# Two units of self-attention from fp32 heads, their maxima subtracted through a spare row

### What is the reference?

```python
x = x + tanh(g_xattn[0]) * L0_xattn(layernorm(x), ctx)     # similarity attention
x = x + tanh(g_ffn[0])   * L0_ffn(layernorm(x))            # mixture of 8 experts
x = x + tanh(g_xattn[1]) * L1_xattn(layernorm(x), ctx)     # self-, cross-attention, feed-forward
x = x + tanh(g_ffn[1])   * L1_ffn(layernorm(x))            # mixture of 24 experts

# in L1_xattn: B=2, 512 rows, H=128, 16 heads of 8
q = heads(nx @ W_sq + b_sq); k = heads(nx @ W_sk + b_sk); v = heads(nx @ W_sv + b_sv)
s = einsum('bhqd,bhkd->bhqk', q, k) * 8 ** -0.5
p = softmax(s, axis=-1)
so = merge(einsum('bhqk,bhkd->bhqd', p, v)) @ W_so + b_so
```

### Which lines change?

Units 0 and 1 are computed wholly from the fp32 keys and masked queries, two heads at a time. All 32 row tiles of these units are fp32 products in 16 pairs; VectorE writes the maxima into a column that, once transposed on TensorE, lies on partition 3 of each head's group of 32 rows. VectorE subtracts the transposed maxima from that row of the masked queries, and a copy of the keys (`kmax`) has ones there, so the score product itself subtracts the maximum. The order on TensorE puts a pair of score products beside a pair of row tiles of the other two heads. No packed parts of the first two head groups of batch 0 are loaded, the exps of these units go by halves (all four key tiles of two heads, then of the other two), separate `less_max` products remain in steps 8 and 9, and row tiles of unit 2 begin in step 4.

```diff
-LEAD_BANK = (4, 6, 0, 4, 6, 0, 4, 6, 4, 4, 6)
-DIRECT_STEPS = 2
-BY_ROWS = (0, 1, 4, 5)
-RING = (4, 5, 7)
+DIRECT = 2
+SPARE = 3
+PAIRS = [(u, half, t) for u in range(DIRECT) for half in range(2) for t in range(TB)]
+PAIR_BANK = (4, 6, 0, 4, 6, 4, 6, 4, 4, 4, 4, 4, 4, 6, 4, 6)
+LESS_BANK = ((1, 0), (6, 7), (7, 5), (4, 6))
+LEAD = MU * DIRECT
+BY_ROWS = (TB * DIRECT, TB * DIRECT + 1)
+RING = (7, 4, 5)
...
-        tiles_of = [0, 6, 6, 6, 5, 5, 5, 5] + [4] * (TB * UNITS - 7)
+        tiles_of = [0, 0, 0, 0, 5, 5, 5, 5, 5, 5, 5, 5] + [4] * (TB * UNITS - 11)
...
-            load_packed(0, 1)
-            load_packed(0, 0)
             load_packed(0, 2)
+            load_packed(0, 3)
...
+            s.activation(tmp8[0:1, 0:1], ident[0:1, 0:1], ACT.Exp)
+            evac_projection(0, 0, 3)
...
+            s.activation(kmax, kf[:, 0:SEQ], ACT.Identity, bias=hmask[:, 0, SPARE:SPARE + 1],
+                         scale=keep[:, 0:1]).then_inc(act_made, 1)
...
-            s.activation(tmp8[0:1, 0:1], ident[0:1, 0:1], ACT.Exp)
...
+            def pair_max(k):
+
+                u, half, t = PAIRS[k]
+                at, first = PAIR_BANK[k], 64 * half + SPARE
                 dve.wait_ge(s1_mm, k + 1)
-                v.tensor_reduce(mcol[:, u, :].rearrange("p (h t) -> p h t", t=TB)[:, 2 * pair:2 * pair + 2, t],
-                                ps[:, at:at + 2, :], AX.X, ALU.max).then_inc(s1_max, 1)
+                v.tensor_reduce(maxof[half][:, t, first:first + 33:32], ps[:, at:at + 2, :], AX.X, ALU.max).then_inc(s1_max, 1)
+
+            def less_max_of(u, half):
+
+                rows, n = slice(64 * half, 64 * half + 64), 2 * u + half
+                for part, cols in enumerate((slice(0, 3 * P), slice(3 * P, SEQ))):
+                    dve.wait_ge(max_tp, 2 * n + part + 1)
+                    ins = v.tensor_tensor(qmask[u][rows, cols], qmask[u][rows, cols], ps[rows, LESS_BANK[n][part], cols], ALU.subtract)
+                ins.then_inc(vc_ready, 1)
...
+            def pair_of_tiles(k):
+
+                u, half, t = PAIRS[k]
+                same_bank = [i for i in range(k) if PAIR_BANK[i] == PAIR_BANK[k]]
+                if same_bank:
+                    pe.wait_ge(s1_max, same_bank[-1] + 1)
+                for h in (2 * half, 2 * half + 1):
+                    rows = slice(32 * h, 32 * h + 32)
+                    ins = m.matmul(bank(PAIR_BANK[k] + h % 2), qmask[u][rows, t * P:(t + 1) * P], kf[rows, 0:SEQ],
+                                   start=True, stop=True)
+                ins.then_inc(s1_mm, 1)
+
+            def turn_maxima(u, half, tiles):
+                n = 2 * u + half
+                pe.wait_ge(s1_max, TB * n + tiles[-1] + 1)
+                for t in tiles:
+                    ins = tp(ps[:, LESS_BANK[n][t // 3], t * P:(t + 1) * P], maxof[half][:, t, :], P)
+                ins.then_inc(max_tp, 1)
+
+            def direct_scores(u, kt, half):
+
+                e = exp_at(TB * u + kt, half)
+                if kt == 0:
+                    pe.wait_ge(vc_ready, 4 + 2 * u + half + 1)
+                if e >= 2:
+                    pe.wait_ge(s2_exp, e - 1)
+                for j in range(2):
+                    h = 2 * half + j
+                    rows = slice(32 * h, 32 * h + 32)
+                    ins = m.matmul(bank(2 * (e % 2) + j), kmax[rows, kt * P:(kt + 1) * P], qmask[u][rows, :], start=True, stop=True)
+                ins.then_inc(s2_mm, 1)
...
+            for k in range(4):
+                pair_of_tiles(k)
+            project_values(0, 3)
...
+            turn_maxima(0, 0, range(3))
+            pair_of_tiles(4)
+            turn_maxima(0, 0, [3])
...
+            direct_scores(0, 0, 0)
+            pair_of_tiles(5)
...
+            direct_scores(0, 1, 0)
+            pair_of_tiles(6)
+            direct_scores(0, 2, 0)
+            pair_of_tiles(7)
+            turn_maxima(0, 1, range(3))
+            direct_scores(0, 3, 0)
+            turn_maxima(0, 1, [3])
+            direct_scores(0, 0, 1)
+            pair_of_tiles(8)
+            direct_scores(0, 1, 1)
+            pair_of_tiles(9)
+            values(0)
+            project_heads(1, 1, 7)
...
+            for kt in range(TB):
+                st = TB + kt
+                n, end = first_tile[st], first_tile[st + 1]
+                row_tiles(n, n + 1)
+                direct_scores(1, kt, 1)
+                row_tiles(n + 1, n + 3)
+                if kt:
+                    values(st - 1)
+                row_tiles(n + 3, end)
```

More of the change, by code:

```diff
@@ L44 @@
 UNITS = B * HG
-LEAD_BANK = (4, 6, 0, 4, 6, 0, 4, 6, 4, 4, 6)
-LEAD_PAIRS = len(LEAD_BANK)
-LEAD = 2 * LEAD_PAIRS
-DIRECT_STEPS = 2
-MAX_SENT = [0, 4] + [4 * u - 2 for u in range(2, UNITS)]
-BY_ROWS = (0, 1, 4, 5)
-RING = (4, 5, 7)
+DIRECT = 2
[4 more added lines that the diff above has]
+LEAD = MU * DIRECT
+MAX_SENT = [None] * DIRECT + [TB * DIRECT] + [4 * u - 1 for u in range(DIRECT + 1, UNITS)]
+BY_ROWS = (TB * DIRECT, TB * DIRECT + 1)
+RING = (7, 4, 5)
 KQ, KM = 72, 75
@@ L133, in flamingo_kernel @@
         K9 = r1(8192, 8192).bitcast(BF16).rearrange("p (b h t) -> p b h t", b=B, h=NH)
-        probs = [r1(16384 + 1024 * i, 1024) for i in range(4)]
+        probs = [r1(16384 + 1024 * i, 1024) for i in range(4)] + [r1(8192 + 1024 * i, 1024) for i in range(2)]
         qparts = r1(20480, 1536).bitcast(BF16).rearrange("p (i t) -> p i t", i=3)
@@ L139, in flamingo_kernel @@
         krest = R0[:, 0:512]
-        qmask = [R0[:, 512 + 512 * u:1024 + 512 * u] for u in range(2)]
+        qmask = [R0[:, 512 + 512 * u:1024 + 512 * u] for u in range(DIRECT)]
+        kmax = r1(0, 512)
+        maxof = [r1(512 + 512 * half, 512).rearrange("p (t c) -> p t c", t=TB) for half in range(2)]
         qcT = r1(16384 + 2048, 1024)
@@ L353, in flamingo_kernel, with exp_at, probs_of @@
         K_0, Q_0, MASK_1, V_0, K_1, Q_1, V_1 = range(1, 8)
-        tiles_of = [0, 6, 6, 6, 5, 5, 5, 5] + [4] * (TB * UNITS - 7)
+        tiles_of = [0, 0, 0, 0, 5, 5, 5, 5, 5, 5, 5, 5] + [4] * (TB * UNITS - 11)
         first_tile = [min(LEAD + sum(tiles_of[:st]), MU * UNITS) for st in range(TB * UNITS + 2)]
-        early_max_step = {3: 1}
         max_step = {}
[L363 to L367, removed]
+        for u in range(DIRECT + 1, UNITS):
+            max_step[TB * u - 2] = u
+        def exp_at(st, half):
+            if st < TB * DIRECT:
+                return 2 * TB * (st // TB) + TB * half + st % TB
+            return 2 * st + half
+        def probs_of(st, half):
+            if st < TB * DIRECT:
+                return probs[TB + st % 2 if half else st % TB]
+            return probs[(2 * st + half) % 4]
+        tiles_maxed = lambda n: len(PAIRS) + n - LEAD + 1
+        turned = lambda u: 4 * DIRECT + u - DIRECT + 1
         ring_order = []
         for st in range(TB * UNITS + 1):
[L371 to L374, removed]
+            if st == TB * DIRECT:
+                ring_order.append(("max", DIRECT))
+            ring_order += [("row", n) for n in range(first_tile[st], min(first_tile[st] + 3, first_tile[st + 1]))]
             if st in max_step:
                 ring_order.append(("max", max_step[st]))
-            if st % TB == 2 and st >= 6:
+            if st % TB == 2 and st >= TB * DIRECT:
                 ring_order.append(("out", st // TB - 1))
@@ L453, in load_packed @@
                 sp.wait_ge(part_wr[b], 16 * 2 * HG)
-                if b:
-                    sp.wait_ge(ld_qk[hg], 16 * 6 * b)
+                if b and hg >= DIRECT:
+                    sp.wait_ge(ld_qk[hg], 16 * 6)
                 for i in range(3):
@@ L474, in _ @@
             store_parts(1, q_d, qparts)
-            load_packed(0, 3)
             load_packed(1, 0)
@@ L592, in split_maxima @@
             def split_maxima(u):
-                pool.wait_ge(s1_max, maxima_through(MU * (u + 1) - 1))
-                if u:
-                    pool.wait_ge(max_tp, u)
+                pool.wait_ge(s1_max, tiles_maxed(MU * (u + 1) - 1))
+                if u > DIRECT:
+                    pool.wait_ge(max_tp, turned(u - 1))
                 me.link(g.tensor_copy(mparts[:, 0, :], mcol[:, u, :]))
@@ L599, in split_maxima @@
                 g.tensor_tensor(mparts[:, 2, :], mrest[:, :], mparts[:, 1, :], ALU.subtract).then_inc(max_parts, 1)
+            for half in range(2):
+                ins = g.memset(maxof[half], 0.0)
+            ins.then_inc(kbd_ready, 1)
             first_rest_of(kf, krest, kparts, 0, K_0)
@@ L608, in _ @@
             third_part(kf[:, SEQ:N], kparts, 1, 3).then_inc(parts_ready, 1)
-            split_maxima(0)
             third_part(qf[:, SEQ:N], qparts, 1, 4).then_inc(parts_ready, 1)
             value_bias(1, V_1)
-            for u in range(1, UNITS):
+            for u in range(DIRECT, UNITS):
                 split_maxima(u)
@@ L829, in evac_oT, with exp_pair @@
                 s.copy(oT[u % 2], bank(6)).then_inc(oT_ready, 1)
[L831 to L834, removed]
```

(176 more changed lines are left out.)

60 lines of the change are left out of this document (25 added, 35 removed).

### What does the profiler show before the change?

One profiled execution on the slowest core, in us unless ns is written; L12 is line 12 of the kernel. 1 busy time (PEld: TensorE's weight loads), 2 busy tenths in 40 slices (PEclk: granted clock), 3 DMA queues, 4 the chain that ended last, 5 costly groups with the idle time before them and its releaser, 6 DMA issues.

```text
span 422.4 us, 7201 instructions
## 1 busy us (share of the span) xinstructions
PE 376.0 (89%) x2733; PEld 215.6 (51%) x2740; DVE 262.4 (62%) x666; ACT 209.4 (50%) x338; POOL 114.5 (27%) x157
## 2 busy tenths in 40 slices
PE   8899799799889989999998899986997899999970
PEld 2776449684333232323332576544574424677860
DVE  5528853232885879898824786626369677673327
ACT  4223312220664557677787496654735544655300
POOL 4210378752272063000000000020000046651342
PEclk9859599999999999999999999998999998889995
DMA  4499612314044552000000000003999677331232
GB/s 118 116 132 310 224 51 80 98 38 121 6 114 142 156 127 68 0 2 3 3 1 2 0 0 2 1 2 138 392 310 290 219 250 247 99 105 39 52 92 62
DMA packets 33727, 44.48 MB, mean 105 GB/s; under 512 B 4162, under 2 KB 19530, under 8 KB 33692
## 3 DMA queue, kind: packets, MB, share of 16 engines
q1 hardware_dynamic: 30596, 36.89, 30.0%
q0 software_dynamic: 2688, 7.02, 5.9%
q10 hardware_dynamic: 408, 0.10, 0.1%
HBM read 31.67 MB, written 12.21 MB: 104 GB/s over the span
## 4 chain that ended last, share of the span: by engine, by line
PE 51%; DVE 12%; DMA 6%; ACT 6%; issue 4%; POOL 3%; SPq 0%; POOLq 0%; DVEq 0%; ACTq 0%
PE ps L1821 6%; PE ps L1537 6%; PE ps L2136 6%; PE ps L1751 6%; PE ps L1802 5%; PE ps L2165 3%; PE ps L1942 2%; PE ps L1995 2%; PE ps L2086 2%; PE ps L1706 2%; PE ps L1951 2%; PE ps L1692 2%; DMA R<-h_d,srow 1%; ACT R L880 1%; POOL R L666 1%
## 5 line engine op out<-in xcount | busy, mean ns | idle before, releaser
L841 ACT ACTIVATE R<-ps 128x1024 f32<-128x1024 f32 x64 | 62.9, 1022 | 28.9 <-PE ps L1802 19.7
L1347 DVE TENSOR_REDUCE early<-ps 128x1 f32<-128x512 f32 x106 | 66.7, 685 | 8.4 <-PE ps L1751 8.0
L1537 PE MATMUL ps<-ident,R 128*77 128x128 f32 (+1 forms) x216 | 33.0, 287 | 7.2 <-DMA R<-disp_d 2.8
L1537 PEld LDWEIGHTS ps<-ident,R 128*77 128x77 f32 (+1 forms) x216 | 24.8, 148 | 26.4 <-issue 9.9
L1751 PE MATMUL ps<-R 72*128 72x512 bf16 x106 | 35.6, 382 | 0.7 <-DVE early L1347 0.6
L655 POOL DMA_INDIRECT R<-h_d,srow x16 | 16.7, 1046 | 71.8 <-DMA h_d<-ff 64.8
L1802 PE MATMUL ps<-R 75*128 75x512 bf16 (+1 forms) x120 | 34.8, 379 | 0.1
L1821 PE MATMUL ps<-R,vaug 128*9 128x512 f32 x256 | 33.5, 595 | 0.6 <-ACT R L841 0.6
L1541 PE MATMUL ps<-early,ones_b 128*128 128x512 bf16 x102 | 27.0, 415 | 1.9 <-POOL ident L515 1.6
L560 POOL DMA_INDIRECT disp_d<-R,srow x16 | 16.9, 1056 | 28.6 <-DVE srow L1240 24.1
L1751 PEld LDWEIGHTS ps<-R 72*128 72x128 bf16 x106 | 9.5, 96 | 26.5 <-DVE early L1347 17.9
(11 more groups left out here) (355 smaller groups left out, 731.6 us busy)
## 6 DMA issues: line engine op xcount, KB each, us to landing
R<-in_L_ffn_W_dram SPq DMA_DIRECT2D x1, 6144.0 KB, 21.3
h_d<-R SPq DMA_DIRECT2D x12, 256.0 KB, 3.0
R<-k_d SPq DMA_DIRECT2D x24, 96.0 KB
R<-q_d SPq DMA_DIRECT2D x24, 96.0 KB
R<-in_L_ffn_w_dram SPq DMA_DIRECT2D x1, 2048.0 KB, 17.3
h_d<-ff SPq DMA_DIRECT2D x6, 256.0 KB, 2.5
disp_d<-R SPq DMA_DIRECT2D x1, 1032.0 KB, 12.2
R<-disp_d SPq DMA_DIRECT2D x4, 258.0 KB, 4.0
```

The costliest lines, as they stand in the source:

```text
L841: s.activation(probs[idx % 4], ps[:, 2 * (idx % 2):2 * (idx % 2) + 2, :].rearrange("p b t -> p (b t)"), ACT.Exp, scale=QK_SCALE).then_inc( ...
L1347: v.tensor_reduce(mcol[:, u, col:col + 1], bank(ring_bank("row", n)), AX.X, ALU.max).then_inc(s1_max, 1)
L1537: return m.transpose(dst, src, ident[0:k, 0:k])
```

### How long did it take before?

| what | before |
|---|---|
| median of 3 runs | 436.71 us (428.08 to 438.79) |
| profiled execution: time | 424.12 us |
| its span | 422.4 us |
| busy: TensorE, VectorE, ScalarE, GpSimd | 376.0, 262.4, 209.4, 114.5 us |
| granted TensorE clock, mean | 0.945 of full speed |

### Faster or slower?

Change in run time: +3.0%.

The changed kernel takes 442.33 us (median of 4 runs, 438.3 to 450.51); the kernel before 432.39 (4 runs, 426.58 to 438.79). The ratio is 1.030, with a 95% interval of 1.019 to 1.042: slower, though a change of just under 2% is not excluded. Ratios here leave out runs more than 1.5% above the fastest of the same kernel, so they differ from the quotient of the medians. Runs of either kernel spread by some 3%, and part of that has a cause that the traces show, the granted clock of TensorE.

The account below looks back on a forecast made before the run. The prediction took a chain between three engines, then TensorE and VectorE together, as the bound. A head start eaten by step 8 and about 3 us, less overlap, for the smaller reserve gave 0 to 4 us later: 438 us, range 427 to 446.

Parts of the forecast that it names:

- The likeliest case: Whole kernel: time within 2% of the kernel before, chance 0.68.
- a chain of three engines: Around the change: a chain between three engines bounds the kernel first, then TensorE and VectorE together; no size given.
- nearly as much: TensorE, new start: dropped maxima-adding products, twelve bf16 score pairs, ten row tiles and a load wait nearly offset about 13 us.
- the 13 us of added two-head products: TensorE, units 0 and 1: about 21 groups of fp32 products instead of about nine add about 13 us.
- The wait for packed loads: TensorE, old start: a wait for packed loads would be removed; no separate size given.
- 162 against 161.23: Step 8's first exp: expected near 162 us, against 161.23 in the kernel before.
- The early start: Start of the exps: the first would come near 122.8 us, 5.4 us earlier.
- eaten before step 8: Ahead of step 8: the head start is used up, its exp coming near 162 us against 161.23.
- The reserve of row tiles: Steps 8 to 11: reserve falls from 28 to 20, five tiles per step, separate maxima products; about 3 us minus overlap.
- Between 0 and 4 us: Whole kernel: the sum of the forecast's terms, between 0 and 4 us later.

### Why was the prediction right or wrong?

The time was inside the range: 442.33 us against 438, with 427 to 446 given. That was in good part luck. The forecast was 1.3 us above the 436.71 us measured before the change, and the sum behind it 0 to 4 us; the change cost 9.9 us by the medians, and the range was wide enough to hold it. The likeliest case, within 2%, was not what came: the ratio is 1.030 (1.019 to 1.042).

The main cause is TensorE work. TensorE is busy 95% of the self-attention phase (from the first head projection to the last exp), and the change puts more on it than it takes off. With the clock at its full level in both, the phase takes 118.6 us before and 127.9 after (in a variant of the changed kernel where products of zeros fill TensorE's longer waits), 9.3 us more. By TensorE's busy time about 6.5 us of the 9.3 are work and 2.8 are waits. This split is an account, not an experiment: the kernels with work taken off TensorE lost too much to the clock to give a size. The changed kernel without the zeros is 9.9 us slower by the medians, and some 13 by the ratio; what is above 9.3 has the size of what the clock took in its two traces (3.4 and 5.1 us), but is within the spread of the runs.

- Bound named: a chain of three engines first, then TensorE and VectorE together. In fact TensorE throughout. VectorE waited 12.1 us for the products of the pairs, and leaving out transposes and subtractions of the maxima gave an estimated 3.3 us at the full clock, about 2 of which are the 16 transposes. That estimate is weak, since 15.4 us had to be taken off for the clock.
- The step that failed: that what is removed comes to "nearly as much" as the 13 us of added two-head products. A slot is one group of fp32 products side by side on TensorE. Added were 14 slots of about 1 us (23 for 9, where 21 were forecast) and 16 transposes at about 0.12 (seven in a row in 0.82), which the sum left out: some 16 us. Removed to step 8 were 8 pairs of products that add the maxima (0.55 start to start, 4.4), 12 score pairs (0.43, 5.2) and 10 row tiles (0.22, 2.2): 11.8. The wait for packed loads, counted as removed too, was not there: in the phase of the kernel before TensorE waits for no DMA. Eight more row tiles (1.8) were not saved but postponed. That leaves 2.4 us of added work, and one step's value products (1.0), which now run ahead of step 8's first exp, make it 3.4; the trace at the full clock has 3.3 more work and 0.9 of waits there. So step 8 comes 4.2 us later, counted from the start of the phase, where 0.8 was forecast (162 against 161.23).
- The early start was right: 5.4 us forecast, 5.1 measured from the first head projection to the first exp (18.3 to 13.2, at the full clock). So was its fate, that it is eaten before step 8.
- The reserve of row tiles was right in kind: 20 ahead where there were 28. Its price was forecast at about 3 us minus an overlap. Steps 8 to 11 cost 2.8, but not as forecast: 1.7 are work, less than forecast because one step's value products had moved ahead of them, and 1.1 are waits, 0.97 of it for GpSimd, which splits the maxima of the next unit; the kernel before had such a wait, of 1.01 us, earlier. It went on: steps 12 to 27 cost another 2.3, by four more row tiles (0.9), by a wait of 0.5 for the load of the maxima and one of 0.2 for their split, and by 0.7 that is not traced to a line. That term was missing. The reserve was not tried by itself.
- "Between 0 and 4 us" was thus 9.3: 4.2 to step 8, 2.8 in steps 8 to 11, and 2.3 for the missing term.
- The clock was not in the sum. It fell to 0.5 in the phase of the first trace after, for 6.8 us, and of a second one, for 10.2. But it fell for 13.7 us in a second trace of the kernel before too, where the phase grew by 5.7 us. It explains part of the spread of both kernels, and not the difference. In kernels that kept the new start and its wait of 1.8 to 2.0 us ahead of the first row tiles it fell there in five of six traces, and in none of three with the old wait of 1.57 us; with that wait filled it did not fall in the one trace. That the change makes falls more frequent is likely, and open. With the waits filled the clock held in the trace, but the times did not fall measurably (1.036 against 1.031 of the changed kernel, intervals over 2% wide).

### What carries over to other kernels?

Before taking bf16 products over 72 rows for fp32 products over 32, count slots on TensorE: a two-head slot costs as much as a four-head one unless the other rows are filled in the same moment, and 14 of 32 pairs here found no partner. An earlier start of a phase is worth nothing if the engine that bounds it gets more work before the steady part: here the first exp came 5.1 us earlier and the phase ended 9.3 us later. Work that is only postponed is paid later: the four steps behind the new units took 2.8 us longer, and the sixteen after them 2.3. When runs of one kernel spread by some per cent, take a second trace of the kernel before, and compare stretches at the same granted clock.

### What did the runs show of the hardware?

In the phase the granted clock of TensorE had only the levels 1.00 and 0.5 (2.4 and 1.2 GHz), but for the slices of 1 us in which it changed, and it fell at places that changed from execution to execution of the same code: at 152 us in one and at 111 in another of the changed kernel, at 132 or not at all in the kernel before. Once low it can stay low while TensorE is busy without a gap. With the score products cut to 32 columns:

```profile
153.00:178.00 25.00, 25.00 (x93) 6.90 (x89) 17.67 (x27) 6.48 (x7) 4.68 (x9) 0.52 0.31 95
```

25 us at 0.52, TensorE busy in all of them. In that kernel less work on TensorE went with more time lost to the clock (22.2 us, against 3.4 and 5.1 in the two traces of the changed kernel).
